# Splitting the last samples' feature pairs into an early part (23 features) and a late part (4 features)

### What does this kernel compute?

```python
F, D = 26, 128                                     # 512 samples
e = jnp.stack([tbl_f[ids[:, f]] for f in range(F)], axis=1)      # 512 x 26 x 128
sd = jnp.einsum('bfd,bd->bf', e, dense)            # 26 products with the dense row
ss = jnp.einsum('bfd,bgd->bfg', e, e)
pairs = ss[:, iu, ju]                              # 325 pairs above the diagonal
z = jnp.concatenate([dense, sd, pairs], axis=1)
h = jnp.concatenate([z, dense], axis=1)            # 512 x 607
h = jnp.maximum(h @ W_top1 + b_top1, 0.0)          # 512
h = jnp.maximum(h @ W_top2 + b_top2, 0.0)          # 256
y = h @ W_top3                                     # 512 x 1
```

### What does the change do?

The features are reordered: the first 12 gathered, the ten looked up, the dense row, and then the four features of each tile's last bank. In the last tile 23x23 products are made without bank 15, and their 253 pairs go through `z`, `zT` and layer 1. Bank 15 is turned behind them; a second set of 128 matmuls makes products of all 27 features with the last four, from which the other 98 pairs come (`z` has 354 places instead of 351, three of them with weight zero). Layer 2 of tile 2 moves behind the early products, the accumulators of the last tile change places, and `keep_warm` goes. In the other tiles the products stay whole, in the new layout of `z`.

```diff
-SH = NF // 2
-ROWS = NF + SH
-ZF = 9
-ZT = NF // ZF
-ZP = ZF * SH
+QB = 4
+FE = NF - QB
+SH = FE // 2
+ROW_L = FE + SH
+ROW_Z = ROW_L + QB
+ROWS = ROW_Z + 2
+ZK = (5 * FE, 5 * FE, FE + QB * FE + 9)
+ZS = (0, ZK[0], ZK[0] + ZK[1])
+ZT = len(ZK)
+ZN = sum(ZK)
...
+FIRST = NGA - QB
+SLOTS = GATHERED[:FIRST] + PICKED + [F] + GATHERED[FIRST:]
...
 TURNS = [("rows", i) for i in range(10)] + [("pairs", 0), ("rows", 10), ("rows", 11), ("pairs", 1),
-         ("rows", 12), ("rows", 13), ("pairs", 2), ("rows", 14), ("rows", 15), ("pairs", 3)]
+         ("rows", 12), ("rows", 13), ("pairs", 2), ("rows", 14), ("pairs", 3), ("rows", 15), ("last", 3)]
...
-            if c == 0:
-                return L[:, 0, 0:P]
-            if c < 3:
-                return flat(T % 2)[:, 512 * (c - 1):512 * (c - 1) + P]
-            return flat((T - 1) % 2)[:, 0:P]
-
-        def last_turned(i):
-
-            return TP[(turn("pairs", T - 1) + i) % 2][0:ZP, 0, :]
+            if c < 2:
+                return flat(T % 2)[:, 512 * c:512 * c + P]
+            return L[:, c - 2, 0:P]
+
+        def scored(t):
+
+            return L[:, 1, 0:H2] if t < T - 1 else flat((T - 1) % 2)[:, 0:H2]
+
+        def from_rows(t, a, dims):
+
+            full = G[:, t % 2, :, :]
+            return bass.AP(full.tensor, full.offset + a, [list(full.ap[0])] + dims)
+
+        def z_part(t, a, b, n):
+
+            return z[:, t % 2, a:b].rearrange("p (s i) -> p s i", i=n)
...
+        def columns_of(n):
+
+            a = QB * n if QB * n < FIRST else FE
+            return slice(a, a + QB)
...
-                    copy(zT[0:ZP, t % 2, :, :], tp[0:ZP, 0:ZT, :]).then_inc(s_zc, 1)
+                    copy(zT[0:ZK[2], t % 2, :, :], tp[0:ZK[2], 0:ZT, :]).then_inc(s_zc, 1)
                 else:
-                    for i in range(ZT):
-                        act.wait_ge(s_z, ZT * t + i + 1)
-                        copy(zT[0:ZP, t % 2, i, :], last_turned(i)).then_inc(s_zc, 1)
+                    act.wait_ge(s_z, ZT * t + 2)
+                    copy(zT[0:ZK[0], t % 2, 0:2, :], tp[0:ZK[0], 0:2, :]).then_inc(s_zc, 1)
+
+            def last_late():
+
+                t = T - 1
+                act.wait_ge(s_g, 3 * T)
+                copy(z_part(t, ZN - 9, ZN, 3), from_rows(t, SLOT * (ROW_L + 1) + FE, [[SLOT, 3], [SLOT + 1, 3]])).then_inc(s_zl, 1)
+                act.wait_ge(s_z, ZT * T)
+                copy(zT[0:ZK[2], t % 2, 2, :], TP[turn("last", t) % 2][0:ZK[2], 0, :]).then_inc(s_zc, 1)
...
             relu1(2)
+            pairs(3)
             features(15)
-            pairs(3)
+            last_late()
             relu1(3)
...
-            def swap(t):
-
-                dve.wait_ge(s_gram, t + 1)
+            def swap(t, late):
+
+                dve.wait_ge(s_gram, t + 1 + (late and t == T - 1))
                 by_pair = GP[t % 2][:, :, 0:NF].rearrange("p r g -> p g r")
-                if t >= 2:
-                    dve.wait_ge(s_zp, ZT * (t - 1))
-
-                def turned(a, b):
-                    g = a if a < NF else a - NF
+
+                def turned(a, b, g):
                     nc.vector.transpose(G[:, t % 2, a:b, :], by_pair[:, g:g + b - a, :]).then_inc(s_g, 1)
 
-                def circular(i, ready):
-                    dve.wait_ge(s_g, 4 * t + ready)
-                    full = G[:, t % 2, :, :]
-                    copy(z[:, t % 2, ZF * i:ZF * (i + 1), :],
-                         bass.AP(full.tensor, full.offset + (SLOT + 1) * ZF * i + SLOT,
-                                 [list(full.ap[0]), [SLOT + 1, ZF], [SLOT, SH]])).then_inc(s_zp, 1)
-
-                turned(1, 22)
-                turned(22, NF)
-                if t >= 2:
-                    dve.wait_ge(s_z, ZT * (t - 1))
-                circular(0, 1)
-                turned(NF, 31)
-                turned(31, ROWS)
-                circular(1, 3)
-                circular(2, 4)
+                if not late:
+                    if t >= 2:
+                        dve.wait_ge(s_zp, 3 * (t - 1))
+                    turned(1, FE, 1)
+                    turned(FE, ROW_L, 0)
+                    if t >= 2:
+                        dve.wait_ge(s_z, ZT * (t - 1))
+                    dve.wait_ge(s_g, 3 * t + 2)
+                    copy(z_part(t, 0, SH * FE, FE), from_rows(t, SLOT, [[SLOT, SH], [SLOT + 1, FE]])).then_inc(s_zp, 1)
+                else:
+                    turned(ROW_L, ROW_Z, FE)
+                    dve.wait_ge(s_g, 3 * t + 3)
+                    copy(z_part(t, SH * FE, ZN - 9, FE), G[:, t % 2, ROW_L:ROW_Z, 0:FE]).then_inc(s_zp, 1)
+                    if t < T - 1:
+                        copy(z_part(t, ZN - 9, ZN, 3),
+                             from_rows(t, SLOT * (ROW_L + 1) + FE, [[SLOT, 3], [SLOT + 1, 3]])).then_inc(s_zp, 1)
...
-            swap(0)
-            swap(1)
+            dve.wait_ge(s_fill, 3)
+            swap(0, False)
+            swap(0, True)
+            swap(1, False)
+            swap(1, True)
             score(0)
-            swap(2)
+            swap(2, False)
+            swap(2, True)
             score(1)
+            swap(3, False)
             score(2)
-            swap(3)
+            swap(3, True)
             score(3)
 
         @block.tensor
...
+                whole = t < T - 1
                 if m == 0:
...
+                    pe.wait_ge(s_et, NB * (t + 1) - (not whole))
...
+                n = NF if whole else FE
                 for r in range(8 * m, 8 * m + 8):
                     for q in range(P // SLOT):
-                        e = ET[:, P * t + SLOT * q + r, 0:NF]
-                        last = nc.tensor.matmul(GP[t % 2][SLOT * q:SLOT * q + NF, r, 0:NF], e, e, start=True, stop=True)
+                        e = ET[:, P * t + SLOT * q + r, 0:n]
+                        last = nc.tensor.matmul(GP[t % 2][SLOT * q:SLOT * q + n, r, 0:n], e, e, start=True, stop=True)
+                if m == 3:
+                    last.then_inc(s_gram, 1)
+
+            def late_products(m):
+
+                t = T - 1
+                if m == 0:
+                    pe.wait_ge(s_et, NB * T)
+                    pe.wait_ge(s_g, 3 * t + 2)
+                for r in range(8 * m, 8 * m + 8):
+                    for q in range(P // SLOT):
+                        n = P * t + SLOT * q + r
+                        last = nc.tensor.matmul(GP[t % 2][SLOT * q:SLOT * q + NF, r, FE:NF], ET[:, n, 0:NF],
+                                                ET[:, n, FE:NF], start=True, stop=True)
                 if m == 3:
                     last.then_inc(s_gram, 1)
 
             def pair_transposes(t):
                 k = turn("pairs", t)
                 evicted(k)
-                for i in range(ZT):
-                    pe.wait_ge(s_zp, ZT * t + i + 1)
-                    nc.tensor.transpose(TP[k % 2][0:ZP, i, :], z[:, t % 2, ZF * i:ZF * (i + 1), :],
+                for i in range(ZT if t < T - 1 else 2):
+                    pe.wait_ge(s_zp, 3 * t + (1, 1, 3)[i])
+                    nc.tensor.transpose(TP[k % 2][0:ZK[i], i, :], z[:, t % 2, ZS[i]:ZS[i] + ZK[i]],
                                         ident[:, :]).then_inc(s_z, 1)
+
+            def last_transpose():
+
+                k = turn("last", T - 1)
+                evicted(k)
+                pe.wait_ge(s_zp, 3 * T - 1)
+                pe.wait_ge(s_zl, 1)
+                nc.tensor.transpose(TP[k % 2][0:ZK[2], 0, :], z[:, (T - 1) % 2, ZS[2]:ZN], ident[:, :]).then_inc(s_z, 1)
...
                     if c == 0:
+                        pe.wait_ge(s_g, 3 * (T - 1))
+                    if c == 2:
                         pe.wait_ge(s_h1, T - 1)
-                    if c == 1:
-                        pe.wait_ge(s_g, 4 * (T - 1))
                     if c == 3:
-                        pe.wait_ge(s_g, 4 * T)
+                        pe.wait_ge(s_h2, T - 1)
...
-            def last_transposes(i):
-
-                if i < 2:
-                    evicted(turn("pairs", T - 1) + i)
-                else:
-                    pe.wait_ge(s_zc, T)
-                pe.wait_ge(s_zp, ZT * (T - 1) + i + 1)
-                nc.tensor.transpose(last_turned(i), z[:, (T - 1) % 2, ZF * i:ZF * (i + 1), :], ident[:, :]).then_inc(s_z, 1)
-
             def last_pairs(i, cs):
 
-                k = ZP + (i == ZT - 1)
-                pe.wait_ge(s_zc, T + i)
+                k = ZK[i] + (i == ZT - 1)
+                pe.wait_ge(s_zc, T + (i == ZT - 1))
                 for c in cs:
                     last = nc.tensor.matmul(last_parts(c), wp[0:k, i, P * c:P * (c + 1)],
                                             zT[0:k, (T - 1) % 2, i, :], start=False, stop=i == ZT - 1)
...
-            def keep_warm(n):
-
-                evicted(turn("pairs", T - 1) + 1)
-                for k in range(n):
-                    nc.tensor.transpose(TP[(turn("pairs", T - 1) + 1) % 2][:, 1, :], ident[:, :], ident[:, :])
```

(109 more changed lines are left out.)

### Where does the old version spend its time?

How to read it: one execution, slowest core, us unless ns; L and a number is a source line. 1 busy time by engine, 2 the same in 40 slices (tenths; PEclk the granted TensorE clock), 3 DMA queues, 4 the chain that set the end, 5 groups by cost and what they waited for, 6 DMA issues and landing times.

```text
span 108.8 us, 3410 instructions
## 1 busy us (share of the span) xinstructions
PE 92.7 (85%) x1486; PEld 77.7 (71%) x1486; DVE 53.0 (49%) x115; ACT 54.1 (50%) x71; POOL 69.6 (64%) x72
## 2 busy tenths in 40 slices
PE   4959898699999999974998649997999896969891
PEld 4946586388788888844986539886888786847790
DVE  3389999395997997990000710064004700035201
ACT  4048939999999999996302330015004322200330
POOL 3878787788777777777677777677777773000000
PEclk9999999999999999999999999999999999999999
DMA  1698699879889412899212222211221211000000
GB/s 32 197 367 316 186 415 384 301 140 315 313 246 331 139 48 63 197 342 351 71 48 54 72 53 56 54 48 48 62 68 51 54 48 48 0 6 6 0 6 1
DMA packets 7013, 15.07 MB, mean 138 GB/s; under 512 B 1762, under 2 KB 2530, under 8 KB 6998
## 3 DMA queue, kind: packets, MB, share of 16 engines
q1 hardware_dynamic: 4950, 10.65, 28.8%
q0 software_dynamic: 2048, 4.20, 14.3%
HBM read 14.82 MB, written 0.02 MB: 136 GB/s over the span
## 4 chain that ended last, share of the span: by engine, by line
POOL 58%; issue 18%; PE 15%; DMA 5%; POOLq 1%; ACT 1%; DVE 0%; ACTq 0%; DVEq 0%
POOL rows L297 58%; PE L L700 4%; DMA rows<-in_tbl,idx 3%; PE GP L626 2%; PE L L655 2%; PE GP L685 2%; DMA idx<-in_ids 2%; POOLq L69 1%; PE TP L611 1%; PE L L685 1%; PE TP L716 1%; PE GP L669 1%; PE L L650 1%; PE L L710 1%; ACT h1T L337 1%
## 5 line engine op out<-in xcount | busy, mean ns | idle before, releaser
L297 POOL DMA_INDIRECT rows<-in_tbl,idx x64 | 68.7, 1074 | 20.5 <-issue 18.9
L450 DVE STREAM_TRANSPOSE G<-GP 128x672 f32<-128x672 f32 (+3 forms) x16 | 7.1, 484 | 30.0 <-PE GP L626 30.0
L560 PE MATMUL GP<-hot,hi 128*128 128x512 f32 x50 | 19.2, 406 | 1.7 <-ACT hi L305 1.1
L512 DVE TENSOR_SCALAR hot<-idq,key 128x1024 fp32r<-128x1024 int16 x26 | 20.1, 784 | 0.0
L564 PE MATMUL GP<-hot,lo 128*128 128x512 f32 x50 | 18.6, 394 | 0.0
L494 DVE TENSOR_TENSOR lo<-raw,hi 128x384 fp32r<-128x384 f32 (+2 forms) x30 | 15.6, 529 | 4.4 <-ACT hi L305 4.3
L305 ACT ACTIVATE ET<-TP 128x512 f32<-128x512 f32 x16 | 9.3, 589 | 12.8 <-PE TP L611 12.8
L305 ACT ACTIVATE hi<-raw 128x1024 fp32r<-128x1024 f32 (+2 forms) x11 | 11.4, 1036 | 7.2 <-DMA raw<-in_tbl 7.2
L560 PE MATMUL L<-hot,hi 128*128 128x512 f32 (+1 forms) x36 | 13.0, 373 | 1.4 <-ACT hot L398 1.4
L626 PE MATMUL GP<-ET 128*27 128x27 f32 x1024 | 12.2, 192 | 1.7 <-issue 1.6
L611 PE MATMUL TP<-ident,rows 128*128 128x128 f32 x64 | 9.7, 277 | 4.4 <-DMA rows<-in_tbl,idx 4.4
(11 more groups left out here) (55 smaller groups left out, 94.5 us busy)
## 6 DMA issues: line engine op xcount, KB each, us to landing
raw<-in_tbl SPq DMA_DIRECT2D x6, 512.0 KB, 6.1
idq<-ids SPq DMA_DIRECT2D x8, 256.0 KB, 5.2
raw<-in_tbl SPq DMA_DIRECT2D x3, 640.0 KB, 6.1
rows<-in_tbl,idx POOLq DMA_INDIRECT x64, 4.5
wp<-in_w_pairs SPq DMA_DIRECT2D x1, 702.0 KB
idp<-in_ids_picked SPq DMA_DIRECT2D x2, 256.0 KB, 5.1
raw<-in_tbl SPq DMA_DIRECT2D x2, 256.0 KB, 4.7
h1T<-in_w_dense SPq DMA_DIRECT2D x1, 512.0 KB, 4.0
```

Source lines behind the costliest of these rows:

```text
L297: pool.indirect_dma_start(out=rows[:, t % ROW_TILES, k, :], out_offset=None, in_=tables[f], in_offset=bass.IndirectOffsetOnAxis(ap=idx[:, ...
L450: nc.vector.transpose(G[:, t % 2, a:b, :], by_pair[:, g:g + b - a, :]).then_inc(s_g, 1)
L512: nc.vector.tensor_scalar(hot[:, q % RING:q % RING + w, :].rearrange("k s n -> k (s n)"), row, key[:, kind(j), c:c + 1], None, ALU.is_equa ...
L560: nc.tensor.matmul(bank_of(j)[:, 0:n], hi[:, b, c, :], hot[:, (used(j) + c) % RING, 0:n], start=c == 0, stop=False)
```

### What were the times without the change?

| what | before |
|---|---|
| measured time, median of 3 runs | 111.59 us (111.5 to 112.11) |
| the profiled execution's own time | 110.72 us |
| its span in the trace | 108.8 us |
| TensorE matmuls (PE) busy | 92.7 us (85%) |
| TensorE weight loads (PEld) busy | 77.7 us (71%) |
| VectorE (DVE) busy | 53.0 us (49%) |
| ScalarE (ACT) busy | 54.1 us (50%) |
| GpSimd (POOL) busy | 69.6 us (64%) |
| share of the chain that ended last | POOL 58%, issue 18%, PE 15%, DMA 5% |
| products, L626, 1024 records | 12.2 us busy |
| granted TensorE clock | 9 tenths or more in all 40 slices |

### What happened to the run time?

The edit cost 7.9% of the run time.

The changed kernel takes 121.31 us (median of 4 runs, 119.92 to 122.25) against 111.55 us before: ratio 1.0785, 95% interval 1.067 to 1.09. It is slower, by far more than the range of the prediction allowed. The profiled execution took 122.25 us with a span of 120.2 us, where that of before took 110.72 us with 108.8 us.

The account below looks back on a forecast made before the run. TensorE was taken to bound the end. Adding 2.5 us of records and a partly hidden pause, against 0.8 us of transposes and about 1.3 us of waits removed and a shorter tail, left about 111.6 us, range 110.7 to 112.6.

Parts of the forecast that it names:

- The new records cost 10 ns each, 2.5 us, whatever their columns: Second set of 128 matmuls, last tile: issue of weight loads and matmuls sets the time; 256 new records cost 2.5 us.
- One more pause of 0.5 to 1 us for instructions, half hidden: Dense products: twice as many bring one more pause like the earlier 1.06 us, 0.5 to 1 us, half behind waits.
- A granted clock that stays full: TensorE's clock: the forecast's sum has no term for a fall.
- the case that should have held the other side: Late products and bare tail: two issue pauses fall there, 112.6 us; slower by over 0.5% had chance 0.33.
- Six warming transposes go, a gain of 0.8 us: TensorE's work at the end: six warming transposes are removed, saving 0.8 us.
- About 1.3 us of waiting for bank 14 and layer 1 of tile 2 goes: TensorE near the end: about 1.3 us of waits for bank 14 and layer 1 of tile 2 disappear.
- The tail behind the late products is short, about 3 us to layer 2: Behind the late products: turning, copies, transpose, bias and four matmuls take about 3 us; layer 2 begins near 104.4.
- Late products from 12.2 us after the start of the tail: Last tile: layer 1 of tile 2 starts at 86.6, late products run from 98.8 to 101.3 us.
- The gathers do not matter: End of the kernel: TensorE sets it, not the gathers; nothing waits for bank 15's rows when it is turned at 92.97.

### Why was the prediction wrong?

The prediction had 111.6 us and no change that counts; measured were 121.3 us against 111.6 us, ratio 1.0785. The main cause is the second set of 128 small matmuls of the last tile. With 124 of them left out (and the weights loaded over 112 and 12 partitions) the changed kernel took 111.28 us against 111.2 us for the kernel before it, ratio 0.9895; with all of them and the same load it took 120.51 us, ratio 1.0934.

What they cost can be read as a sum over the tail, which reaches from layer 1 of tile 2 to the end of the last layer 2, in one trace of each kernel: with 4 of the late matmuls left, as changed, and with all of them and the weights loaded over 112 and 12 partitions, as in the run with 4:

| stretch of the tail | 4 late matmuls | changed kernel | difference | all of them, load of the first column | difference |
|---|---|---|---|---|---|
| layer 1 of tile 2 to the first late matmul | 14.06 us | 14.01 us | 0.0 us | 14.32 us | 0.3 us |
| late matmuls | 0.17 us | 4.71 us | 4.5 us | 5.50 us | 5.3 us |
| from there to the end of layer 2 | 5.09 us | 7.71 us | 2.6 us | 8.50 us | 3.4 us |
| sum | 19.32 us | 26.43 us | 7.1 us | 28.32 us | 9.0 us |

Of the 4.5 us, 2.15 us are one pause and 2.4 us the records' own time; the 2.6 us are the same few instructions, nearly all at half clock. With the same load on both sides the 9.0 us of the tail are nearly all of the 9.2 us between the two times (120.51 and 111.28 us). Before, the tail took 19.86 us. The other executions say the same of the clock: its mean was 0.985 or 1.0 in the four with 4 late matmuls, and 0.929 to 0.957 in the eight with all of them and nothing put between.

Point by point:

- **The new records cost 10 ns each, 2.5 us, whatever their columns.** Right: 256 records took 4.71 us, less 2.15 us of pause 2.56 us, and with 27 columns 128 records took 1.27 us before.
- **One more pause of 0.5 to 1 us for instructions, half hidden.** This is the step that failed first. That one more would come was right; its size was taken from the pause of 1.06 us before, which was the sign of a limit. Pauses stand 128 matmul records apart: in the run with two blocks of long transposes among the late products exactly 62 + 18 + 48 records lie between two of them. Such a stretch lasted 3.3 us of work there and was still followed by 0.44 us of waiting, 3.7 us in all, and with one block it was again 3.7 us from the same place (102.93 us) to the end of the pause 128 records further on (106.63 us). Late products run through 128 records in about 1.3 us, so a pause of 2 us or more had to follow: it was 2.15 us in the changed kernel and 2.69 us with the other cut of the load. None of it was hidden, as no wait for another engine stands among the late products; TensorE was idle through all of it. That the missing thing is instructions is a reading, and no run changed the supply itself. For it speak the fixed count, whatever the instructions are, and the instruction queue, which moved one packet of 16 KB between 106 and 108.5 us, about where the pause stands (106.79 to 108.94 us); the line gives packets, MB and their share of the time of 16 engines:

```profile
q8 instruction: 1, 0.02, 2.6%
```

  The Trainium skill (Runtime: NRT & Kernel Launch, on instruction fetch) says that an engine's instructions come in blocks of 16 KiB, 256 instructions. The traces agree: 128 matmul records and their 128 weight loads lie between two pauses. The same place says that the crossing is mostly hidden; here it cost 2.15 us, and the measurement decides.
- **A granted clock that stays full.** This is the second step that failed: a fall was never put into the sum, not even in the case that should have held the other side (two pauses, 112.6 us). After the pause the clock fell to 1.2 GHz at 109.5 us, and what took 5.09 us at full clock took 7.71 us. With two blocks of transposes among the late products the pauses shrank to 0.33 and 0.44 us, the clock stayed at 2.4 GHz in the tail, and 4.2 us of added work cost no time: 119.98 us (ratio 1.0757) against 120.51 us (1.0934) without them. Filling only the first pause was not enough: another of 1.82 us came 128 records later and the clock fell behind it (120.54 us).
- **Six warming transposes go, a gain of 0.8 us.** Wrong in sign for the kernel before: with them alone taken out its clock fell at 99.8 us, the tail grew by 2.1 us and the time by 1.2% (0.1% to 2.3%). It is not the main cause, as the kernel with 4 late matmuls has none of them and keeps its clock.
- **About 1.3 us of waiting for bank 14 and layer 1 of tile 2 goes.** Right that it goes: before, matmuls waited 0.26 and 0.84 us there, and in the changed kernel for no other engine from 91.4 us to the end of the early products. The chain behind them took the gain back, as the point on the start of the late products shows.
- **The tail behind the late products is short, about 3 us to layer 2.** Right at full clock: 3.18 us with 4 late matmuls (103.55 to 106.73). In the changed kernel, at half clock, it took 5.44 us (110.10 to 115.54).
- **Late products from 12.2 us after the start of the tail.** Too early: 14.0 us. The early products and dense parts took 4.5 us in place of 3.3, 0.8 us of it a pause that was not charged; and the chain from layer 2 through turning, copy and three matmuls to the copied bank took 3.5 us in place of 2.9.
- **The gathers do not matter.** They do in part of the executions. In the profiled one TensorE waited 5.6 us for bank 6 (2.3 us before) and the clock fell there too, which put the tail 4.7 us back. The new cut of the weight load may have a small share: with the load cut at 115 partitions in the kernel before, the time grew by 1.4% (0.1% to 2.6%), though its executions overlap with those of the uncut load. The Trainium skill (DMA: Bandwidth & Descriptors, on how many engines a DMA uses) says that a DMA takes the largest divisor up to 16 of its slowest dimension, which by that rule makes 5 engines of 115 rows and 13 of 117 (an estimate). The landing times fit that: `w2s` behind the load took 12.1 us with 115 and 6.7 us with 117 rows. But waits of 3.8 and 5.3 us came with the other cut as well, so what else delays that bank in single executions stays open. It is not what makes the change slow: with the other cut and a tail that began at 87.20 us, 0.5 us after that of before, the kernel took 120.51 us.

### What carries over to other kernels?

Very short matmuls had two prices here: their own time (2.6 us for 256 records) and a pause by count (2.15 to 2.69 us). Where a profile shows pauses called issue inside a dense run, count the records between them; here another dense run of that length brought a pause of its own, and splitting a computation into an early and a late part with twice as many small instructions is judged by that. The fall of the clock behind the pause cost as much again (2.6 to 3.4 us), so put the clock at half level over the rest of the tail into the sum as a case, and read what a warming block is worth by taking it out alone.

### What did the runs show that was not expected?

- 4.2 us of identity transposes among the late products cost no time (119.98 us with them, 120.51 us without): they filled pauses, and the clock stayed full.
- The granted clock held through transposes of the identity: it was 1.00 through the stretches with 18 of them, and in the traces of the kernel before, six of them (0.81 us) were the difference between a full clock and a fall of 6.8 us.
- How a load is cut reaches loads behind it: `w2s`, the load behind the pair weights, landed after 14.1 us in the changed kernel and after 7.0 us in it with the pair weights loaded over 112 and 12 partitions.
